# Output stores issued by ScalarE instead of SyncE in a graph-attention layer with residual and layer norm

### What is the reference?

```python
Wh = matmul(x, W)                      # per head
Wh1 = matmul(Wh, a[:, :, :F, :]); Wh2 = matmul(Wh, a[:, :, F:, :])
e = leaky_relu(Wh1 + Wh2, 0.2)
att = softmax(where(adj == 0, -9e15, e), axis=-1) * adj
x = layernorm(x + elu(matmul(att, Wh)))
```

### What was edited?

The store of each output tile, with its wait for the norm, leaves SyncE's program and stands in ScalarE's, behind the pair of norms in the loop and behind each norm in the last batch. The tiles stored, their sizes and their semaphores stay. SyncE's loads of x still wait for these stores.

```diff
@@ sync
-            def store_y(b, t):
-                sp.wait_ge(normed, 4 * b + t + 1)
-                sp.dma_start(out_rows[b, t], x_sb[:, t, :]).then_inc(y_out[t], 16)
...
                 if after > 0:
                     load_next_adj(b + 1, 1)
-                if before > 0:
-                    store_y(b - 1, 0)
-                    store_y(b - 1, 1)
                 if after > 0:
                     turn_x(b + 1, 1)
                 load_next_x(b, 0, before)
...
                 if after > 0:
                     turn_x(b + 1, 2)
-                if before > 0:
-                    store_y(b - 1, 2)
-                    store_y(b - 1, 3)
                 load_next_x(b, 2, before)
                 load_next_x(b, 3, before)
...
             whole_loop(sp, batch)
-            for t in range(T - 1):
-                store_y(B - 1, t)
             sp.wait_ge(left_normed, 1)
@@ scalar
+            def store_y(b, t):
+                act.wait_ge(normed, 4 * b + t + 1)
+                act.dma_start(out_rows[b, t], x_sb[:, t, :]).then_inc(y_out[t], 16)
+
...
                     norm(p, 0)
                     norm(p, 1)
+                    store_y(p, 0)
+                    store_y(p, 1)
                 if after > 0:
                     part_planes(b + 1, 1, 1)
                 keep_adj(b, s, 2, before)
...
                     norm(p, 2)
                     norm(p, 3)
+                    store_y(p, 2)
+                    store_y(p, 3)
                 keep_adj(b, s, 3, before)
...
             norm(B - 1, 0)
+            store_y(B - 1, 0)
             exp_half(0, left_below_done, left_exp_done)
             exp_half(1, below_done, exp_done)
             norm(B - 1, 1)
+            store_y(B - 1, 1)
             norm(B - 1, 2)
+            store_y(B - 1, 2)
             norm_right()
```

### What did one profiled run look like?

The page is one execution under the profiler, slowest core; times in us unless marked ns, Lnnn a source line. Parts: engine busy times, 40 slices in busy tenths (PEclk is TensorE's granted clock), DMA queues, the critical chain, the costliest instruction groups (busy, mean ns, idle before and its releaser), DMA issues.

```text
span 1896.7 us, 25182 instructions
## 1 busy us (share of the span) xinstructions
PE 1864.8 (98%) x8210; PEld 1543.3 (81%) x8210; DVE 1471.4 (78%) x1887; ACT 1072.9 (57%) x1331; POOL 220.0 (12%) x590
## 2 busy tenths in 40 slices
PE   8999999999999999999999999999999999999995
PEld 6888888888888888888888888888888888888884
DVE  4877787777977778877779777888777797777886
ACT  5555565455555555654555555556555555555554
POOL 0011100111101111001111011110011110111103
PEclk9999999999999999999999999999999999999997
DMA  7675556765566765567655667555776656675543
GB/s 239 162 204 158 139 156 193 197 179 151 148 182 180 204 159 141 156 193 197 175 153 149 183 180 201 160 144 156 193 196 180 151 148 183 180 197 162 137 125 127
DMA packets 408058, 323.35 MB, mean 170 GB/s; under 512 B 340192, under 2 KB 340192, under 8 KB 407904
## 3 DMA queue, kind: packets, MB, share of 16 engines
q1 hardware_dynamic: 407888, 322.77, 63.0%
q10 hardware_dynamic: 144, 0.26, 0.0%
HBM read 173.02 MB, written 67.11 MB: 127 GB/s over the span
## 4 chain that ended last, share of the span: by engine, by line
PE 64%; DVE 11%; DMA 7%; issue 7%; ACT 5%; SPq 4%; POOL 2%; DVEq 0%; ACTq 0%; POOLq 0%
PE pairs L438 48%; PE pairs L504 16%; DMA turning<-turning 7%; ACT turning L588 2%; DVE p_sb L860 2%; SPq L277 2%; DVE stats L879 2%; DVE v_sb L855 1%; DVE prod L788 1%; ACT x_sb L666 1%; DVE wh_lo L781 1%; SPq L249 1%; DVE x_sb L866 1%; POOL rstd L377 1%; DVE e_row L793 1%
## 5 line engine op out<-in xcount | busy, mean ns | idle before, releaser
L438 PE MATMUL pairs<-w_hi,xT_hi 128*128 128x512 f32 x2048 | 798.2, 390 | 5.3 <-DVE xT_lo L766 3.2
L438 PE MATMUL pairs<-w_lo,xT_hi 128*128 128x512 f32 x2048 | 797.9, 390 | 0.0
L438 PE MATMUL pairs<-w_hi,xT_lo 128*128 128x512 f32 x2048 | 797.9, 390 | 0.0
L438 PEld LDWEIGHTS pairs<-w_hi,xT_hi 128*128 128x128 f32 x2048 | 385.3, 188 | 86.4 <-DVE xT_lo L766 4.1
L438 PEld LDWEIGHTS pairs<-w_hi,xT_lo 128*128 128x128 f32 x2048 | 385.2, 188 | 80.1
L438 PEld LDWEIGHTS pairs<-w_lo,xT_hi 128*128 128x128 f32 x2048 | 385.2, 188 | 79.8
L588 ACT ACTIVATE turning<-x_stage 128x2048 uint16<-128x2048 uint16 x126 | 239.3, 1899 | 272.5 <-DMA turning<-turning 269.3
L504 PE MATMUL pairs<-wh_hi,adjT 128*128 128x512 f32 x992 | 386.0, 389 | 0.3 <-DVE prod L788 0.3
L504 PE MATMUL pairs<-wh_lo,adjT 128*128 128x512 f32 x992 | 385.9, 389 | 0.0
L775 DVE COPY x_joined<-turning 128x2048 uint16<-128x2048 uint16 x126 | 168.3, 1336 | 191.5 <-DMA turning<-turning 190.9
L666 ACT ACTIVATE x_sb<-x_sb,shift,rstd 128x1024 f32<-128x1024 f32 x127 | 154.3, 1237 | 170.1 <-POOL shift L383 168.2
(11 more groups left out here) (72 smaller groups left out, 1141.2 us busy)
## 6 DMA issues: line engine op xcount, KB each, us to landing
x_stage<-in_x SPq DMA_DIRECT2D x128, 512.0 KB, 3.7
x_sb<-in_x SPq DMA_DIRECT2D x128, 512.0 KB, 4.0
out<-x_sb SPq DMA_DIRECT2D x127, 512.0 KB, 3.9
adj_int<-in_adj SPq DMA_DIRECT2D x128, 256.0 KB, 3.4
v_sb<-in_W SPq DMA_DIRECT2D x8, 256.0 KB, 7.2
x_sb<-in_W SPq DMA_DIRECT2D x8, 256.0 KB, 7.7
adjT_b<-adj_b SPq DMA_TRANSPOSE x128, 3.5
turning<-turning SPq DMA_TRANSPOSE x126, 5.3
```

The lines of the kernel that those rows point to most:

```text
L438: mm = pe.matmul(pairs[:, WH_PAIR[t], cols(c)], xs[:, t % 2, k, :], ws[:, k, cols(c)], start=(k == 0 and i == 0), stop=(k == K - 1 and i = ...
```

### How long did it take before?

| | |
|---|---|
| median of 3 runs | 1900.06 us (1899.29 to 1900.95) |
| profiled execution | 1898.54 us, span 1896.7 us |
| TensorE matmuls busy | 1864.8 us, 98% |
| VectorE busy | 1471.4 us, 78% |
| ScalarE busy | 1072.9 us, 57% |
| DMA, mean of the 16 engines | 63.0% of the span, nearly all of it in SyncE's queue (q1) |
| TensorE idle before the matmuls of L438 / L504 | 5.3 us / 0.3 us |
| a store of 512 KB (L258) | 379 ns median on SyncE's queue, 3.9 us to landing |
| granted TensorE clock, mean | 0.994 |

### What happened to the run time?

The edit cost 1.5% of the run time.

The kernel became slower: 1927.64 us median (1923.58 to 1933.51), where the kernel before took 1899.39 us on the same chips; the ratio is 1.0152, 95% interval 1.0131 to 1.0173. The profiled execution has a span of 1927.9 us, 31.2 us more than before.

The account below looks back on a forecast made before the run. The prediction took TensorE to bound the loop and summed 1900.06 us, 0 for the loop and 0.9 for the end to about 1901 us. It predicted 1901.5 us, with a range of 1898.5 to 1920 us.

Parts of the forecast that it names:

- TensorE sets the time: In the loop TensorE waits almost nothing, 0.3 us in all; the move pays only if it touches that engine's inputs.
- ScalarE loses about 1.1 us behind the second pair of norms: In the loop, issuing two stores costs 1.00 us, about 1.1 us with the wait for the norm's end.
- the issues that SyncE no longer makes give 0.9 us back: In the loop, SyncE's transpose of x loses two issues ahead of it, so its chain begins about 0.9 us earlier.
- the two cancel: In the loop, ScalarE's 1.1 us loss and SyncE's 0.9 us gain roughly cancel; prod's 1.1 us margin stays.
- The loop gives 0 us: Over the loop, the margin before the aggregation matmuls stays, so the time changes by 0 us.
- The named way to be slower: In the loop, queues cannot issue together; TensorE idles 0.7 us in 31 batches, about 1923 us; slower by over 0.2%: 0.37.
- The end, 0.9 us: In the last batch, store issues delay the half exponentials by 0.5 us and the last norm by another 0.4 us.
- the issue behind the third norm: In the last batch, this store issue on ScalarE delays the last norm by another 0.4 us.
- The delay of the half exponentials: In the last batch, the store issue behind the first norm delays the half exponentials by 0.5 us.

Follow-up runs that it names:

- one half alone: Against the kernel before, only the loop's stores of tiles 0 and 1 moved to ScalarE: 1897.78 us, ratio 0.9963.
- the other half alone: Against the kernel before, only the loop's stores of tiles 2 and 3 moved to ScalarE: 1988.06 us, ratio 1.0446.

### Why was the prediction wrong?

**The main cause.** With all stores issued by ScalarE, the two stores of 512 KB behind the second pair of norms run in ScalarE's DMA queue beside the x transpose that SyncE has issued 0.5 us earlier. The transpose then lands after more than 11 us in 28 of 32 cases (15.6 us at most, 12.27 us in one batch), where it took 5.2 us with the stores behind it in one queue. VectorE joins the turned tile before it makes the next v_sb (what ScalarE's exponential of an aggregated tile starts from), and TensorE waits 19.9 us for v_sb in 16 batches. Its matmuls are busy 10.7 us longer; some 5 us of that is the granted clock, which fell to 0.50 behind the three longest waits. Together this is 30.6 us of a growth of the span by 31.2 us. When SyncE held the transpose until both stores had landed, with every store still on ScalarE, the time was 0.9984 (0.9973 to 0.9994) of the kernel before.

**TensorE sets the time, so the move cannot gain much and can cost: it held as far as it went.** TensorE was 98% busy. The best that any placement brought was 0.9963 of the kernel before. But the cost was looked for only in a ScalarE result that comes late, and it came through a transfer.

**ScalarE loses about 1.1 us behind the second pair of norms, the issues that SyncE no longer makes give 0.9 us back, and the two cancel: no loss came at this place, but the terms were mis-sized.** The next ScalarE instruction started 820.91 - 818.64 = 2.27 us after the start of that pair before, and 833.82 - 830.92 = 2.90 us after: 0.63 us, as the first issue runs under the second norm. The first pair, which the prediction left out, adds 0.72 us (862.16 - 859.71 = 2.45 us became 819.57 - 816.40 = 3.17 us), and it lies in the same chain. The relief was larger: beside the two issues, 0.95 us, the transpose of tile 1 landed after 5.07 us and not 7.3 us, as its queue no longer held two stores in front of it. So prod did not become late: in one batch of the kernel before, prod ended 826.04 - 824.92 = 1.1 us ahead of the first aggregation matmul, and in the changed kernel 839.99 - 837.86 = 2.1 us ahead of it. That both sides are real was shown by taking the relief away: with ScalarE waiting and issuing at every place, but with small stores and SyncE's own still ahead of that transpose, the kernel took 1.0199 of the time before, and TensorE waited 32.4 us for prod. With the first pair stored whole by ScalarE, so that the relief was back, and only the second pair small, it took 0.9988 and that wait was gone.

**The loop gives 0 us: this step failed.** The loop gave nearly the whole 31.2 us. The step followed one chain, to prod, and took every DMA to last as long as before. What the stores would run beside was not asked. The rows for that question were there: a transpose being issued from 819.44 to 822.72, norms that end inside it, and DMA engines busy 95 to 110% by the profile's own measure around it.

**The named way to be slower, that ScalarE stands until SyncE has issued its transpose, 1923 us: near the measured 1927.64 us by luck, wrong in mechanism.** ScalarE's stores began to issue at 832.30, within the issue of the transpose (831.83 to 835.68), and took 0.339 us each in the median, 0.435 us at most. ScalarE never stood for SyncE; the collision was in the transfers.

**The end, 0.9 us: over-sized.** From the start of the last matmul of L438 (L426 after) to the end of the span it was 1896.7 - 1859.4 = 37.3 us before and 1927.9 - 1890.4 = 37.5 us after. The last norm did begin later, 1920.30 - 1890.4 = 29.9 us behind that matmul where it had been 1888.74 - 1859.4 = 29.3 us. Of this half microsecond 0.34 us are the issue behind the third norm, which stands on the chain that ended last, much as forecast. The delay of the half exponentials, 0.6 us, mostly did not reach the end, and the last store landed after 2.76 us in place of 3.13 us.

The Trainium skill, "DMA: Bandwidth & Descriptors", section "Issuing engines are not separate DMA queues", says that DMAs started by different engines run on the same 16 DMA engines and interleave, so that a second issuer saves only issue time. By that rule no bandwidth was to be had from the move, and the trace agrees: the bytes went at 290 GB/s with one queue and at 207 GB/s with two. By the same rule the move would save issue time and cost nothing; here the measurement decides, and it cost 1.5%. Its section "Queues, rings and completion order" has each DMA engine go round the queues packet by packet; that fits what the trace shows, packets of both queues in the same microseconds (from 836 to 837, 40 of ScalarE's queue and 222 of SyncE's), but the order of packets within one engine no run here shows.

What stays open is why the mixture is slower than the sum. The records of packets narrow it to a minority that stand long: with the median unchanged at 18 ns, the transpose's packets of 256 bytes took 41 ns in the mean instead of 21 ns, and the stores' packets of 4 KB 300 ns instead of 161 ns. Either large stores beside a transpose, or any two busy queues, could do it: no run put loads or other copies beside it. It is shown that small stores (32 KB each) beside the transpose do not, since it landed within 6.5 us. Open too is how the 84 us divide that the kernel with only the stores of tiles 2 and 3 on ScalarE lost. Its transposes were late and it lacked the relief; TensorE waited 50.5 us for prod and 8.8 us for v_sb.

### What carries over to other kernels?

Moving a DMA to another engine's queue changes what it runs beside; look for a transfer that the critical path needs and that is in flight at the new moment, and time its landing, not only the issue. If the two collide, keep both in one queue or hold one until the other has landed: here a wait ahead of the critical transpose brought the kernel from 1.0152 to 0.9984 of the time before. When a store stands ahead of a critical transfer in a queue, moving just that store can help. It is worth splitting such a change: here one half alone took 0.9963 of the time before, the other half alone 1.0446.

### What did the runs show of the hardware?

- Two stores of 512 KB and an x transpose of 512 KB, with 1.3 MB of loads, took 10 us in one queue (290 GB/s) and 14 us in two (207 GB/s), with the DMA engines busy all the time. Busy DMA engines are not DMA engines at their rate.
- The same stores directly in front of the transpose in one queue let it land within 6.9 us of its issue; in a second queue beside it they made it over 11 us in 28 of 32 cases, 15.6 us at most.
- Of packets in flight beside those of another queue, most took as long as ever (18 ns for 256 bytes, 159 ns for 4 KB in the median), but the means went from 21 to 41 ns and from 161 to 300 ns.
- Two queues issued at the same time: a store's issue on ScalarE stayed at 0.34 us beside SyncE's transpose issue of 3.85 us. The issue of that transpose became longer, from 3.3 us in the median before to 4.4 us.
- After a TensorE wait of 3.04 us the granted clock stood at 0.50 and matmuls took 0.64 us for some 3.5 us; three such stretches cost some 5 us on top of the 19.9 us of waits.
